# Projection matmuls in steps of two weight units, with other waits on loads and write-backs

## What was changed

The matmuls of two units (16 of the 32 contraction blocks, a `half`) become one step. Within it the loop over the row blocks `m` is outside and that over `k` inside; the waits on `w` stand at `m == 0`, and a unit counts as used at `m == 3`. The count waited for is now the same for both units of a pair: in chunk 0 the loads up to the pair's second, in later chunks one load more. In chunk 0 a load waits for one or two write-backs more than before. From the second group of columns on, the wait on evictions is taken for each bank by itself.

```diff
                             if prev < 48:
-                                e.wait_ge(sem["wbk"].h, 16 * (prev + 1))
+                                e.wait_ge(sem["wbk"].h, 16 * min(prev + 2 + (prev % 2), 48))
...
                         qkv_ord[0] += 1
-                        unit_w_val[ug] = 16 * min(qkv_ord[0] + 2, 48 * (c + 1), TOTAL_QKV_DMAS)
+                        tblk = ((qkv_ord[0] - 1) % 48) // 2
+                        if c == 0:
+                            lookahead = min(max(3, 2 * tblk + 2), 48)
+                        else:
+                            lookahead = min(48 * c + 2 * tblk + 3, 48 * (c + 1))
+                        unit_w_val[ug] = 16 * min(lookahead, TOTAL_QKV_DMAS // 16 if False else lookahead)
+                        unit_w_val[ug] = min(unit_w_val[ug], 16 * max(TOTAL_QKV_DMAS, 1))
...
-                    e.wait_ge(sem["evq"].h, sem["evq"].v)
+                    if ni == 0:
+                        e.wait_ge(sem["evq"].h, sem["evq"].v)
+                    evq_base = sem["evq"].v
                     njj = 4 if kind == "qg" else 1
                     ins = None
                     for jj in range(njj):
-                        for k in range(32):
-                            uu = u0 + jj * 4 + (k // 8)
-                            if k % 8 == 0:
-                                e.wait_ge(sem["w"].h, unit_w_val[uu])
-                            slot = (uu * 8 + (k % 8)) % WSLOTS
+                        for half in range(2):
                             for m in range(MT):
-                                ins = e.matmul(banks[m], xnT_ap(k, m),
-                                               wring[:, slot * 512:(slot + 1) * 512],
-                                               start=(jj == 0 and k == 0), stop=False)
-                            if k % 8 == 7:
-                                sem["wc"].inc(ins)
-                                assert unit_done[u0 + jj * 4 + (k // 8)][1] == sem["wc"].v
+                                if ni > 0 and jj == 0 and half == 0:
+                                    e.wait_ge(sem["evq"].h, evq_base - 3 + m)
+                                for k in range(half * 16, half * 16 + 16):
+                                    uu = u0 + jj * 4 + (k // 8)
+                                    if m == 0 and k % 8 == 0:
+                                        e.wait_ge(sem["w"].h, unit_w_val[uu])
+                                    slot = (uu * 8 + (k % 8)) % WSLOTS
+                                    ins = e.matmul(banks[m], xnT_ap(k, m),
+                                                   wring[:, slot * 512:(slot + 1) * 512],
+                                                   start=(jj == 0 and half == 0 and k == half * 16),
+                                                   stop=False)
+                                    if m == MT - 1 and k % 8 == 7:
+                                        sem["wc"].inc(ins)
+                                        assert unit_done[uu][1] == sem["wc"].v
```

## The program it belongs to

```python
xn = layernorm(x)                       # x: 16384 x 4096, f32
q = xn @ Wq + bq                        # 4096 x 4096
k = xn @ Wk + bk                        # 4096 x 1024, repeated over 4 heads
v = xn @ Wv + bv                        # 4096 x 1024, repeated over 4 heads
scores = einsum('bsdh,bseh->bsde', q, k) / sqrt(128)   # one 128x128 matrix a token
attn = softmax(scores, axis=-1)
out = einsum('bsde,bseh->bsdh', attn, v)
ffn = xn @ dequant(qweight, scales, zeros).T + 2 * (xn @ lora_A.T) @ lora_B.T
result = x + out + ffn
```

## Where the time went without the edit

| what | value |
|---|---|
| time, median of 2 runs | 7578.1 us (7555.8 to 7600.4) |
| the profiled execution's own time | 7583.0 us |
| its span, slowest core (core 4) | 7581.4 us |
| spans of the 8 cores | 7505.4 to 7581.4 us |
| mean granted TensorE clock, cores | 0.685 to 0.691 |
| PE (TensorE matmul) busy | 3974.7 us, 52% |
| DVE, ACT, POOL busy | 18%, 16%, 4% |
| DMA over the span | 508.58 MB, mean 67 GB/s |
| matmuls of L450 (projections), 6144 | 2228.2 us busy, 1348.6 us idle before them |

### Profiler output for the unedited kernel

One profiled execution on the slowest core, in us unless ns is written; L12 is line 12 of the kernel. 1 busy time (PEld: TensorE's weight loads), 2 busy tenths in 40 slices (PEclk: granted clock), 3 DMA queues, 4 the chain that ended last, 5 costly groups with the idle time before them and its releaser, 6 DMA issues.

```text
span 7581.4 us, 53904 instructions; the slowest of 8 cores (7505.4 to 7581.4 us)
## 1 busy us (share of the span) xinstructions
PE 3974.7 (52%) x17600; PEld 1634.4 (22%) x17600; DVE 1350.5 (18%) x2259; ACT 1229.9 (16%) x1664; POOL 272.7 (4%) x518
## 2 busy tenths in 40 slices
PE   1434345555535666555552666655553566655555
PEld 0111112222212222222221222222221222222222
DVE  3000001223330000222322000122333000022233
ACT  3000001232231000222223000122223000022222
POOL 0000000000000000000000000000000000000000
PEclk9766676557767878556775778655776778755677
DMA  2333332012221221002221222101332122100222
GB/s 64 90 99 93 96 94 60 6 32 100 104 83 62 72 72 69 6 6 72 103 106 66 70 72 69 36 6 34 104 104 86 59 72 71 65 6 6 76 99 92
DMA packets 146717, 508.58 MB, mean 67 GB/s; under 512 B 68100, under 2 KB 68308, under 8 KB 97302
## 3 DMA queue, kind: packets, MB, share of 16 engines
q0 software_dynamic: 62128, 378.23, 16.1%
q1 hardware_dynamic: 52840, 72.35, 2.8%
q10 hardware_dynamic: 31488, 54.56, 1.9%
HBM read 458.34 MB, written 84.03 MB: 72 GB/s over the span
## 4 chain that ended last, share of the span: by engine, by line
PE 42%; DMA 22%; DVE 13%; ACT 11%; issue 9%; ACTq 4%; DVEq 0%; SPq 0%; POOLq 0%
PE pf L450 12%; PE pAB L450 11%; DMA wring<-wbq 6%; PE pAB L860 5%; PE pf L860 5%; ACT wring L831 5%; DVE Mb L602 4%; ACTq L551 3%; DMA wring<-wq 3%; PE pAB L660 3%; ACT Et L704 2%; PE pV L677 2%; DMA wbq<-wring 2%; DMA wring<-wbk 2%; DVE dqs L812 2%
## 5 line engine op out<-in xcount | busy, mean ns | idle before, releaser
L450 PE MATMUL pf<-wring,xnT 128*128 128x512 bf16 x3072 | 1132.7, 457 | 1348.6 <-DMA wring<-wbq 501.3
L450 PE MATMUL pAB<-wring,xnT 128*128 128x512 bf16 x3072 | 1095.4, 443 | 0.0
L860 PE MATMUL pf<-wring,xnT 128*128 128x512 bf16 x2048 | 713.5, 511 | 506.6 <-ACT wring L831 506.6
L704 ACT ACT_TABLE_LOAD x64 | 82.1, 1283 | 4204.7 <-PE pAB L660 4204.7
L450 PEld LDWEIGHTS pf<-wring,xnT 128*128 128x128 bf16 x3072 | 327.3, 111 | 1875.9 <-issue 1650.9
L831 ACT ACTIVATE wring<-dqs 128x2048 bf16<-128x2048 int32 x256 | 488.8, 1909 | 585.8 <-DVE dqs L809 271.1
L583 PE MATMUL pAB<-k_sh,qg_sh 8*128 8x128 bf16 x2048 | 318.0, 285 | 348.7 <-DMA k_sh<-k_rm 332.7
L660 PE MATMUL pAB<-qg_sh,k_sh 9*128 9x128 bf16 x2048 | 370.1, 285 | 191.5 <-DMA qg_sh<-Mt_s 171.0
L450 PEld LDWEIGHTS pAB<-wring,xnT 128*128 128x128 bf16 x3072 | 347.0, 113 | 519.5 <-issue 274.6
L860 PE MATMUL pAB<-wring,xnT 128*128 128x512 bf16 x2048 | 452.5, 379 | 0.0
L860 PEld LDWEIGHTS pf<-wring,xnT 128*128 128x128 bf16 x2048 | 227.8, 119 | 986.6 <-issue 898.8
(11 more groups left out here) (95 smaller groups left out, 1606.8 us busy)
## 6 DMA issues: line engine op xcount, KB each, us to landing
qtb<-qt POOLq DMA_DIRECT2D x128, 1024.0 KB, 5.1
wring<-wbq POOLq DMA_DIRECT2D x96, 1024.0 KB, 5.1
wring<-wq POOLq DMA_DIRECT2D x32, 1024.0 KB, 7.9
xt<-xin SPq DMA_DIRECT2D x16, 2048.0 KB, 7.7
wbq<-wring ACTq DMA_DIRECT2D x32, 1024.0 KB, 4.4
xr<-xin POOLq DMA_DIRECT2D x128, 256.0 KB, 6.0
out<-cmbU SPq DMA_DIRECT2D x128, 256.0 KB, 2.0
wring<-wbk POOLq DMA_DIRECT2D x24, 1024.0 KB, 5.2
```

The lines of the kernel that those rows point to most:

```text
L450: ins = e.matmul(banks[m], xnT_ap(k, m), wring[:, slot * 512:(slot + 1) * 512], start=(jj == 0 and k == 0), stop=False)
L704: i2 = e.activation(dst, src, AF.Exp, scale=INVSQ)
L860: ins = e.matmul(banks4[m], xnT_ap(k, m), wring[:, slot * 512:(slot + 1) * 512], start=(k == 0), stop=(k == 31))
```

## A guess before measuring

The prediction took the projections to be bound by load waits that no matmul overlaps, plus slow starts, half of which go. Savings of 468 us (chunks 1 to 3) and 211 us (chunk 0) from 7578 gave about 6900 us, range 6790 to 7110.

## Measured

Change in run time: -7.7%.

The changed kernel takes 6986.9 us (median of 11 runs) beside 7602.6 us (median of 10) of the kernel before. The ratio is 0.9229, 95% interval 0.9186 to 0.9272, so 7.7% are gone. Some executions of either kernel run with one die at a lower clock: the ratio leaves them out, the medians do not, which is why these differ by 8.1% (615.7 us). In the profiled executions the slowest core's span fell from 7581.4 to 6969.3 us. The 6986.9 us are inside the range of the prediction, 87 us above its likeliest value.

What follows compares the result with a forecast made beforehand.

Steps and rivals of the forecast that it cites:

- all of the gain into the projections: Stage that forms q, k and v: the whole saving of 679 us falls there; no other stage changes.
- The wait of a pair in chunks 1 to 3: Projections, chunks 1 to 3: both loads land in about 7 us, so a pair takes 23.1 us, not 29.6.
- the case of two loads one after the other: Projections: if a pair's loads run in sequence (9 and 16 us), only 450 us are saved: 7125 us.
- The slow starts: Projection matmuls: 2.2 us a unit from the low clock after its wait; half go, a pair's matmuls take 16.0 us.
- The term that was too large: Projections, chunks 1 to 3: 6.5 us saved on each of 72 pairs, 468 us.
- Chunk 0: Projections of chunk 0, with write-backs: a pair takes 35.2 us in place of 44.0, 211 us saved over 24 pairs.
- The order with m outside: Projection matmuls: no loss expected by the repeated bank, as L860 already uses this order, 48 matmuls in 12.6 us.

## Looking back

### Why the prediction was right, and where its sum was off

**The main cause.** The kernel became 7.7% faster because TensorE waits for a load once for every two weight units, not once for every unit. Before, each unit waited until the load two beyond its own had landed. That load fills the slots that the unit just before has given up, so it is issued only when TensorE stops, and its whole round trip is waited for: in chunk 1 on one core 44 waits of 5.75 us, 253.1 us. The unit's own weights had been issued 34 us before it began. The changed kernel waits once for a pair: 23 waits of 7.2 us, 165.0 us. With half of the waits, half of the starts at the lower clock go too. On another core, in the same chunk, waiting fell by 91.9 us and the busy time of the same matmuls by 47.4 us, 139.3 us in all.

Two runs show that it is the waits. With steps of one unit and the old counts waited for, but the new order of the loops and the eviction waits by bank kept, the kernel took 7594.7 us, like the kernel before (ratio 1.001). With the matmuls in the order of the kernel before and the waits of the change kept, it took 6874.2 us, less than the changed kernel's 6986.9. No run lets a unit wait for its own load alone, so whether the count could be lowered further, and what of the remaining 165 us a chunk would go, is open.

**Where the time went.** I had put all of the gain into the projections. Right: on core 4 their four stages shrank by 615.5 us and its whole span by 619.1 us.

**The wait of a pair in chunks 1 to 3.** I had forecast about 7 us from the DMA share of a single load (3.1 us of all engines). Measured: 6.9 to 7.3 us from the issue of the second load. I had priced the case of two loads one after the other at 450 us saved; its own terms give (6.5 - 2) x 72 + (8.8 - 3) x 24 = 463 us. It did not happen. The Trainium skill, "DMA: Bandwidth & Descriptors", section "Anatomy of one DMA — SWDGE (gpsimd) path", gives a load of this kind a fixed part of about 2.0 us and a part that grows with the bytes, at 436 GB/s. As an estimate from that page, 1 MB is 4.4 us and 2 MB behind one fixed part 6.8 us. The trace has 5.1 us for one load, and for two, issued 1.7 us apart, 9.0 us from the first issue to the last landing. So the second load adds 3.9 us where the page's figure would add 2.4: less than a second round trip, but more than that estimate.

**The slow starts.** I had said that each step begins at the low clock because of its wait, that this costs about 2.2 us a step, and that half of these costs go. That is right, in cause and in size. With matmuls put into the waits the granted clock of the kernel before rose from 0.80 to 0.98 and a later chunk fell from 693 to 703 us to 634 to 642 us. Half of the starts of a chunk, 24 x 2.2 = 53 us, was the forecast; the busy time of the matmuls fell by 47.4 us of the 139.3 us that chunk 1 lost on that core. The Trainium skill, "TensorE: Matmul & The Clock Gate", "HAM oscillation — how this bites in real kernels", describes a matmul loop whose waits for a DMA send TensorE back to the lower clock at every step. The trace agrees: after each 5 to 8 us wait matmuls start 0.43 us apart (1.2 GHz) and then 0.216 us (2.4 GHz).

**The term that was too large.** The sum multiplied the full cadence by all 24 pairs of a chunk: 24 x 29.6 = 710 us before and 24 x 23.1 = 554 us after, 156 us saved. Measured: 693 to 703 and 560 to 566 us, 131 to 139 us on cores 2 and 4. Not every step waits. The first step of a chunk finds its loads done, as those slots come free in the FFN. In the kernel before, the last two units wait for nothing new either, because the count is capped at the chunk's 48 loads, and unit 46 has already waited for the 48th. So before there are 45 steps with a wait and three without, 45 x 14.8 + 3 x 6.9 = 687 us, and after 23 with one and one without, 23 x 23.6 + 16 = 559 us: 128 us. The term was too large by 17 to 25 us a chunk, 68 us in all on core 4 (468 forecast, 399.6 measured).

**Chunk 0.** I had forecast that the waits on write-backs leave nothing ahead, that a pair takes 35.2 us in place of 44.0, and that 211 us go. Measured: a pair takes 34.4 us, and the stage went from 1020 to 804 us on core 4, 216 us. But six cores of the profiled execution took only 953 to 969 us there before, so for them 154 to 165 us went: I had read the rate from one of the two slow cores and taken it for all, and that the term hit on core 4 is in part luck. With chunk 0 alone put back the kernel took about 7190 us, 200 us more than the changed one; core by core its span was longer by 160 to 214 us.

**What is left of the difference.** The forecast of 6900 us was 87 us too low. On core 4 the forecast saving was 679 us and the measured one 615.5 us, which is 63.5 us of it. The rest is that the kernel before measured 7602.6 us in the comparison and not the 7578.1 us that I started from.

**The order with m outside.** I had said that it loses nothing, as the matmuls of the FFN run so. In TensorE it does lose nothing (64 matmuls in 16.05 us, with the slow start in it). But the argument looked only at the matmuls. The order keeps both units of a pair in use until 8 matmuls before its end, so the first unit's slots reload late, 1.7 us ahead of the second's and not 6.9 us. With k outside and all waits of the change kept a later chunk took 510 to 519 us, not 560 to 566 (but for one chunk on two cores), and the kernel was 113 us faster than the changed one.

### What to carry to other kernels

When a step waits for a load, ask first which load it is. Here it was one that the step before had only just released, though the step's own weights had long been issued, so TensorE waited out a whole round trip every time. Count the steps that wait so, not the bytes: the gain came with changed wait counts alone, in the same ring and without a new order of the matmuls. Then look at the order inside the step, because it decides when each buffer is used up for the last time and so how far the next loads run ahead. To tell waiting from slow starts, read the idle time and the busy time of the same matmuls apart; matmuls put in as a filler cost time of their own. And when a cadence is multiplied out over a stage, take from it the steps that do not wait, at its start and at its end, and read it on more than one core.

### What the runs showed of the hardware that was not expected

- With the waits of a pair and k outside, cores 0 and 1 ran most of chunk 3 with matmuls 0.262 us apart, between the 0.216 and 0.427 us of the two known rates; the chunk took 558.7 and 554.5 us there and 510 to 515 us on the other six cores. The trace shows them in pairs, two starting 0.525 us after the two before. Windows of that line on core 0, chunks 2 and 3, and two such rows of the timeline in chunk 3 (busy us of PE and PEld, clock, DMA share, GB/s):

```profile
3720.00:4220.00 500.00, 368.53 (x1450) 155.17 (x1479) 0.86 0.29 100
5340.00:5890.00 550.00, 417.16 (x1477) 167.45 (x1506) 0.74 0.26 91
...
5599.74 0.70 PE L461 MATMUL pAB<-wring,xnT 128*128 128x512 bf16 x2
5600.26 0.70 PE L461 MATMUL pf<-wring,xnT 128*128 128x512 bf16 x2
```

  The mean granted clock was 0.74 there and 0.86 a chunk earlier with the same work. The Trainium skill, "TensorE: Matmul & The Clock Gate", "Seeing it yourself", names a peak-current limiter that takes a whole die to 13/16 of the clock once three of its cores run dense matmuls. 0.216 / 0.262 = 0.82 agrees with the ratio. That a whole die is taken doesn't agree: cores 2 and 3 of the same die took 513 and 511 us in this chunk. The same spacing stands in other traces, always on both cores of a pair: cores 2 and 3 in chunk 0 of this run (827 and 822 us, 788 to 798 us on the other six), and cores 4 and 5 in chunk 2 of the run with chunk 0 put back (583 and 581 us, 560 to 565 us on cores 0 to 3). What sets it off isn't settled by these runs.
- Chunk 0 with steps of one unit has two paces under the same work: 953 to 969 us on six cores and 1020 us on two (4 and 5), and in the run with chunk 0 put back 1020 us on two others (2 and 3), 957 to 966 us on four, and 982 and 983 us on cores 4 and 5, where some matmuls started 0.262 us apart. In the changed kernel all eight lie within 795 to 810 us. The granted clock by windows was 0.69 on core 4 and 0.74 on core 2, and core 4 waited for loads 582.8 us in that chunk, core 2 545.4 us. The slow pace isn't the rate of the point above: on the cores at 1020 us at most 4 of the 1536 matmuls start 0.262 us after the last. The reason is open.
